# Eight direct pairs in place of ten, and a table fill that is issued ahead

### What is the reference?

```python
ssp = lambda x: softplus(x) - LN2
xa = ssp(x)
g = rbf @ W_k2f                                   # 25000 x 64 @ 64 x 128
xi = ssp(xa @ W_i + b_i)
xj_feat = ssp(xa @ W_j + b_j)
xj = segment_sum(g * xj_feat[dst], src, n_atoms)  # the message sums
m = xi + xj
for l in range(3):
    m = m + (ssp(ssp(m) @ W_res1[l] + b_res1[l]) @ W_res2[l] + b_res2[l])
out = layernorm(x + u * x + (ssp(m) @ W_out + b_out))
```

### What does the change do?

DIRECT goes from 10 to 8, so that the table has two more MB-sized chunks to fill (CCHUNKS, 40 before, is 42), and two more pairs of xi go through `atom_layer_results`. ScalarE issues ten chunks ahead of its first step and then one per unit, four per step, as before: the last is issued in step 7 in place of step 9.

```diff
-    DIRECT = 10
+    DIRECT = 8
+    FILL_NOW = 10
...
             def fill_table(c):
                 act.dma_start(acc_chunks[:, c * CROWS * F:(c + 1) * CROWS * F], start_rows[:, :]).then_inc(s_filled, 16)
 
+            for c in range(FILL_NOW):
+                fill_table(c)
...
-                    if UNITS * g + u < CCHUNKS:
-                        fill_table(UNITS * g + u)
+                    if FILL_NOW + UNITS * g + u < CCHUNKS:
+                        fill_table(FILL_NOW + UNITS * g + u)
```

### What did one profiled run look like?

One profiled execution on the slowest core, in us unless ns is written; L12 is line 12 of the kernel. 1 busy time (PEld: TensorE's weight loads), 2 busy tenths in 40 slices (PEclk: granted clock), 3 DMA queues, 4 the chain that ended last, 5 costly groups with the idle time before them and its releaser, 6 DMA issues.

```text
span 2248.3 us, 39120 instructions
## 1 busy us (share of the span) xinstructions
PE 2016.7 (90%) x9573; PEld 1263.1 (56%) x9695; DVE 1721.1 (77%) x4310; ACT 1965.3 (87%) x3726; POOL 1710.7 (76%) x1863
## 2 busy tenths in 40 slices
PE   3777999999960499999999999999999999999996
PEld 2767998999960244444444444444444444444443
DVE  2566998999960288888888888888888888888886
ACT  2566998999950499999999999999999999999995
POOL 7772776777756456667988888888888888888886
PEclk8888999999985699999999999999999999999998
DMA  8999998999953222333333334433334334433331
GB/s 305 395 403 376 258 272 230 259 264 262 261 141 27 51 103 103 112 112 129 124 136 144 140 149 149 149 143 121 129 138 149 140 149 149 149 129 128 135 140 66
DMA packets 140329, 388.93 MB, mean 173 GB/s; under 512 B 18619, under 2 KB 52135, under 8 KB 135127
## 3 DMA queue, kind: packets, MB, share of 16 engines
q1 hardware_dynamic: 97079, 319.28, 39.6%
q0 software_dynamic: 34496, 25.72, 8.1%
q10 hardware_dynamic: 8672, 42.93, 4.7%
HBM read 228.70 MB, written 159.15 MB: 173 GB/s over the span
## 4 chain that ended last, share of the span: by engine, by line
ACT 46%; issue 16%; PE 2%; POOL 2%; ACTq 1%; DMA 1%; DVE 0%; POOLq 0%; SPq 0%; DVEq 0%
ACT e L680 27%; ACT t L691 19%; PE ps L1190 1%; POOL z L532 1%; ACTq L678 1%; PE ps L1199 1%; POOL message_sums L478 0%; DMA xi_nat<-atom_layer_results 0%; POOL rstd L521 0%; PE ps L1172 0%; ACTq L695 0%; DMA message_sums<-comb,rows 0%; DMA xj_nat<-message_sums 0%; DVE ug L942 0%; POOL x_ring L495 0%
## 5 line engine op out<-in xcount | busy, mean ns | idle before, releaser
L1190 PE MATMUL ps<-ug,w 128*128 128x512 f32 x2352 | 1145.2, 609 | 16.0 <-DVE ug L942 0.5
L942 DVE SCALAR_TENSOR_TENSOR ug<-t,ps 128x512 f32<-128x512 f32 x1176 | 772.5, 684 | 296.3 <-ACT t L691 281.9
L680 ACT ACTIVATE e<-ps 128x512 f32<-128x512 f32 x1372 | 785.2, 623 | 111.9 <-PE ps L1172 111.4
L1190 PEld LDWEIGHTS ps<-ug,w 128*128 128x128 f32 x2352 | 396.4, 188 | 569.3 <-DVE ug L942 480.4
L691 ACT ACTIVATE t<-e,expb 128x512 f32<-128x512 f32 x686 | 513.0, 755 | 1.6
L691 ACT ACTIVATE t<-e 128x512 f32<-128x512 f32 x686 | 451.0, 657 | 1.6
L478 POOL DMA_INDIRECT message_sums<-comb,rows x196 | 313.2, 1598 | 142.5 <-issue 139.8
L532 POOL TENSOR_SCALAR z<-z,rstd,shift 128x128 f32<-128x128 f32 x784 | 339.8, 456 | 20.8 <-POOL shift L527 20.8
L495 POOL TENSOR_TENSOR x_ring<-x_ring,u 128x1024 f32<-128x1024 f32 x98 | 230.6, 2383 | 93.0 <-DMA x_ring<-in_x_dram 93.0
L511 POOL TENSOR_TENSOR xj_nat<-xj_nat,xi_nat 128x1024 f32<-128x1024 f32 x78 | 184.8, 2369 | 141.0 <-DMA xi_nat<-atom_layer_results 141.0
L502 POOL TENSOR_TENSOR x_ring<-x_ring,brow 128x1024 f32<-128x1024 f32 x98 | 231.4, 2396 | 0.0
(11 more groups left out here) (121 smaller groups left out, 2442.1 us busy)
## 6 DMA issues: line engine op xcount, KB each, us to landing
x_ring<-in_x_dram SPq DMA_DIRECT2D x196, 512.0 KB, 5.6
xj_nat<-message_sums SPq DMA_DIRECT2D x98, 512.0 KB, 4.0
out_dram<-z SPq DMA_DIRECT2D x98, 512.0 KB, 2.6
message_sums<-start_rows ACTq DMA_DIRECT2D x40, 1024.0 KB
atom_layer_results<-z SPq DMA_DIRECT2D x78, 512.0 KB, 4.1
xi_nat<-atom_layer_results SPq DMA_DIRECT2D x78, 512.0 KB, 5.6
srow<-source_rows SPq DMA_DIRECT2D x49, 256.0 KB
message_sums<-z SPq DMA_DIRECT2D x20, 512.0 KB, 22.0
```

The costliest lines, as they stand in the source:

```text
L680: nc.scalar.activation(e[:, q, h * HALF:(h + 1) * HALF], ps[:, bank(s, q) + h, :], ACT.Exp, **kw).then_inc(s_exp, 1)
L942: nc.vector.scalar_tensor_tensor(out=target[:, q, half], in0=t[:, q, half], scalar=CAP, in1=ps[:, lo + h, :], op0=ALU.min, op1=ALU.max).th ...
L1190: nc.tensor.matmul(ps[:, bank(s, q) + h, :], w, ug[:, q, h * HALF:(h + 1) * HALF], start=bool(s % 2) and apart(s, q, h), stop=True, skip_g ...
```

### What were the times without the change?

| | |
|---|---|
| median of three runs | 2247.56 us |
| the profiled execution's own time | 2250.07 us |
| its span | 2248.3 us |
| busy share PE / DVE / ACT / POOL | 90% / 77% / 87% / 76% |
| bytes moved | 388.93 MB, mean 173 GB/s |
| chunks of the fill (ScalarE's queue) | x40, 1024 KB each, issued from 12.9 to 202.6 us |
| chain that ended last | ACT 46%; issue 16%; PE 2%; POOL 2% |
| 650 to 700 us | PE busy 6.91, ACT 1.14, POOL 30.07 us |
| 800 to 1000 us | ACT busy 199.61 us |

### What was expected?

It took GpSimd's serial scatter chain as the bound: most of 7.62 us idling removed and step 10 1 us earlier start it 7 to 8 us sooner, and it ends as much earlier. Forecast 2240 us, range 2231 to 2250.

### What happened to the run time?

The kernel now needs 0.59% more time.

The changed kernel takes 2262.81 us (median of six runs, 2258.7 to 2271.58), the kernel before, run again beside it, 2251.05 us (six runs, 2246.45 to 2255.84): a ratio of 1.0059, 95% interval 1.0041 to 1.0076, thus slower: by 11.8 us between the two medians. The profiled execution's span grew by 12.1 us, from 2248.3 to 2260.4 us.

A forecast was written before the change was run, and what follows sets the result against it.

The forecast's parts named there:

- The slower way that the prediction named: Ten chunks ahead delay first gathers, indices and ScalarE 15 us or more; first scatter near 228 us, 2254 us; slower: chance 0.12.
- what bounds the end: After the fill-bound start, 49 serial rounds of four indirect scatters on GpSimd set the time; the second part starts behind them.
- what would gate the first scatter: GpSimd's gathers, held by step 10's edge transpose, end last, after stores and fill; most of 7.62 us idling goes.
- step 10 stays within a few us of where it was; I take 1 us earlier: Step 10's edge transpose, which releases GpSimd's gathers: DMA bounds the steps until then, so it comes 1 us earlier.
- 5 us for two chunks more: Fill before step 10: two extra chunks, 2.1 MB, cost about 5 us at 403 to 411 GB/s.
- 6 us back from the idle queues at the start: First 30 us, at DMA share 0.79 and 268 GB/s: chunks issued at once fill up to about 6 us.
- the sum: First scatter: most of 7.62 us idling removed, step 10 1 us earlier; together 7 to 8 us earlier.
- A round takes about 10.9 us whatever the edge steps do: GpSimd's scatter chain: round length doesn't depend on the edge steps, so the chain ends as much earlier as it starts.

### Why was the prediction wrong?

**The verdict.** 2240 us was forecast with 0.62 for faster; it became 2262.81 us, 11.8 slower than the kernel before. The main cause: the fill is issued within eight steps in place of ten, so step 10, which lets GpSimd's last gather ahead of the scatters go, comes 13.6 us later, and the serial chain of scatters starts and ends later with it (first scatter 6.6 us, last one 12.4 us). The slower way that the prediction named has this core, steps that can't catch up behind the fill and a first scatter near 228 us, and the first scatter did start at 228.2 us. But it got there by a delay of 15 us or more at the start, which isn't the cause (below), and its 2254 us was 9 us short.

**Right: what bounds the end.** The prediction read the first part as a serial chain of 49 rounds of indirect scatters on GpSimd behind which the second part starts. From the last scatter to the end it is 1493.8 us before and 1493.5 after. The two more pairs of the second part cost nothing that shows, as said.

**Right: what would gate the first scatter.** It said that the direct stores and the fill would no longer do so, and that GpSimd's gather, let go by step 10's edge transpose, would. In the changed kernel the last direct store is issued 12.5 us earlier (201.25 us, 213.72 before), and the scatter follows GpSimd's last gather within 0.31 us.

**The step that failed: "step 10 stays within a few us of where it was; I take 1 us earlier."** Step 10's edge transpose let GpSimd go at 225.2 us and not at 211.6. The prediction counted bytes: 5 us for two chunks more, 6 us back from the idle queues at the start. That would hold if DMA bounded the steps all the way to step 10. It does so only as long as the fill lasts. In the kernel before, with four chunks issued per step, the fill ended at 210.9 us, when step 10 had begun. With all issued by step 7 it ended 13.5 us sooner, at 197.4 us, with most of step 8 and all of step 9 still to do, and the steps behind it came at a computing pace of 11 to 12 us with the queues partly empty: from 200 to 210 us the DMA share was 0.46, and 1.01 before the change. An estimate from the stretches: from 200 to 225.2 us the changed kernel moved about 5.6 MB (at 175, 270 and 219 GB/s); at the 405 GB/s that the kernel before still had from 200 to 210 us this takes 14 us and not 25. So about 11 of step 10's 13.6 us come from queues that were no longer full, a loss that the sum put at nothing.

**The main cause, shown.** Front-loading ten chunks alone, with ten direct pairs and not a byte more than before, had step 10 at 226.4 us and the kernel at a ratio of 1.0046 (1.0023 to 1.0069). Eight direct pairs alone, four chunks per step, had step 10 at 208.8 us and a ratio of 1.0004 (0.9981 to 1.0026). The changed kernel with its gathers 30 groups ahead in place of 32, so that the first scatter no longer hangs on step 10, started it at 209.5 us and took 2249.8 us, 13 us less, though its steps were as late as the changed kernel's. So the loss comes from the fill issued within eight steps, and it reaches the end by the gather that waits for step 10.

**Not the cause.** The ten issues at once did hold ScalarE: it began its first function at 33.2 us in place of 14.7. But with the chunks spread evenly over the eight steps ScalarE's first function began at 12.5 us, and the ratio was still 1.0047 (1.0021 to 1.0074). A delay of the first steps hardly reaches step 10 either: step 2's edge load was issued at 55.6 us with the chunks spread, 64.9 in the changed kernel and 75.6 with front-loading alone (62.9 before), and step 10's edge transpose let GpSimd go at 222.5, 225.2 and 226.4 us.

**The second error: the chain taken as rigid.** "A round takes about 10.9 us whatever the edge steps do" gave the end the shift of the start. The figure is a mean of two kinds, rounds beside the steps (11.3 us) and those after them (9.7 us). The start moved by 6.6 us and the end by 12.4: rounds 0 to 5 took 73.7 us in the changed kernel and 67.8 before. From round 6 on both chains start their rounds in the same place behind the steps' edge loads, and they are 12.6 us apart, as the steps are: once there, the chain has the delay of the steps and no longer that of its start.

Gathering 33 groups ahead in place of 32 in the kernel before, which delays its first scatter by 3.8 us, delayed its last one by 19.3 us in the one trace, of a 2270.6 us execution, and gave a ratio of 1.0034 (1.0015 to 1.0054), thus 3.4 to 12.2 us. So the 19.3 us are not typical, and the times alone don't tell a loss of about the delay from a larger one. Over eight traces, rounds that start 4 to 10 us behind a step's edge load take 12.4 us on average and those 1 to 4 us behind it 11.1. Where two such rounds were compared, the extra time was a longer wait for the scatters to land (3.39 us in place of 1.46). That it is the step's own transfers that they meet in the queues is likely, but only argued: no run moved those transfers alone.

This fits what the Trainium skill says in "DMA: Bandwidth & Descriptors", under "Issuing engines are not separate DMA queues": transfers started by different engines end up on the same 16 DMA engines and interleave. The traces agree in so far as the wait between two rounds of GpSimd's scatters differed with their place in the step of SyncE's loads; no run here shows the sharing itself.

**Open.** Why an earlier first scatter gives less than it should: 12.0 us earlier with 30 groups ahead in the changed kernel, yet a ratio of only 0.9989 (0.9972 to 1.0005) to the kernel before. The last scatter was 7.1 us earlier in that trace. Part of the rest has a reason in the traces: the steps of that kernel end later (last edge load at 649.9 us, 636.7 before), so 39 of its rounds start before it and not 37, and fewer are of the quick kind; 1.6 us went in the last eleven rounds. The other 3.4 us went before, where the place in the step may have taken them, but one trace can't show it.

### What carries over to other kernels?

A bandwidth-bound background transfer is worth most while as much other work as possible runs beneath it. Issued sooner, it ended sooner here (197.4 in place of 210.9 us), but by holding up the steps, which then ran on with the queues partly empty; spread it so that its end meets the first thing that needs it. Ahead of moving one gate of a join, ask when each of the other gates opens once the change is in, not when it opened before.

When a serial chain of small DMAs runs beside a periodic loop, don't carry a shift of its start through to its end one to one: compare the lengths of its rounds, and their place in the loop.

### What did the runs show of the hardware?

- Eleven DMA issues of 1 MB each, one behind the other, occupied ScalarE's queue for 19.67 us and kept the engine from its work (first function at 33.2 us), while a single one took 0.34 us in the later steps. What they wait for in those 19.67 us no run shows.
- A chain of four-scatter rounds that started 3.8 us later, by one more group gathered ahead, ended 19.3 us later in one trace, with 11 us steps beside it; by all runs the kernel took 3.4 to 12.2 us more.
- In the changed kernel the chain of scatters started 6.6 us later and from round 6 on ran 12.6 us later, as far as the steps beside it were.
- Once the steps were done, a round took 9.7 us in every trace, against 11.1 to 12.4 us on average beside them, by its place in the step.
